# Stack operands by way of memory in six transfers, and a lap's saves behind the second half's rows

## The edit

The parts go to memory in two transfers, one for q and one for k; after these have landed, one transfer that repeats the k parts three times fills `k_stack`, and three that each repeat one q part fill `q_stack`. The memory copy has another order of its dimensions, and serves the exact pass as well. The writes of values, base, gate and xn stand behind the second half's rows and the x load. ACT waits for the new transfers ahead of `parts`, and no longer for those four writes.

```diff
-N_STACK_DMA = 2 * PARTS * PARTS
-N_SAVED = 4 + 2 * PARTS
+N_SAVED = 4
...
-        parts_dram = nc.dram_tensor("parts_scratch", (B, H, 2, PARTS, DH, S), BF16, kind="Internal").ap()
+        parts_dram = nc.dram_tensor("parts_scratch", (B, 2, PARTS, DH, H, S), BF16, kind="Internal").ap()
...
                     r = ring(sp, i, 1, RING_S)
+                    wait(sp, s_parts, i, 0)
+                    for c in range(2):
+                        sp.dma_start(parts_dram[i + 1][c:c + 1].rearrange("c p d h s -> (c d h) p s"),
+                                     parts[:, :, c * S:(c + 1) * S]).then_inc(s_operands.sem, 16)
+                    wait(sp, s_probs, i, 0)
+                    wait(sp, s_operands, i, 2)
+                    sp.dma_start(k_stack[0:STACK, bass.ds(r * (H * S), H * S)],
+                                 parts_dram[i + 1][1:2].rearrange("c p d h s -> c (p d) (h s)").broadcast_to([PARTS, PARTS * DH, H * S])
+                                 ).then_inc(s_stack.sem, 16)
                     for a in range(PARTS):
-                        for b in range(PARTS):
-                            r0 = (a * PARTS + b) * DH
-                            for dst, part, c0 in ((q_stack, a, 0), (k_stack, b, S)):
-                                if (a, b, c0) == (0, 0, 0):
-                                    wait(sp, s_parts, i, 0)
-                                    wait(sp, s_probs, i, 0)
-                                sp.dma_start(dst[r0:r0 + DH, bass.ds(r * (H * S), H * S)].rearrange("d (h s) -> d h s", h=H),
-                                             parts[:, part, c0:c0 + S]).then_inc(s_stack.sem, 16)
-                    rv = ring(sp, i, 1, RING_V)
-                    for p in range(PARTS):
-                        for c in range(2):
-                            sp.dma_start(parts_dram[i + 1][:, c:c + 1, p:p + 1].rearrange("h c p d s -> d (h c p) s"), parts[:, p, c * S:(c + 1) * S]).then_inc(s_saved.sem, 16)
-                    wait(sp, s_vparts, i, 0)
-                    sp.dma_start(value_dram[i + 1],
-                                 v_parts[:, bass.ds(rv, 1), :, :, :].rearrange("p r t h v -> p (r t h v)")).then_inc(s_saved.sem, 16)
-                    wait(sp, s_base, i, 0)
-                    wait(sp, s_gexp, i, 0)
-                    for kept, ring_buf in ((base_dram, base_r), (gate_dram, gate_r), (xn_dram, xn_r)):
-                        sp.dma_start(kept[i + 1], ring_buf[:, bass.ds(rv, 1), :, :].rearrange("p r t d -> p (r t d)")).then_inc(s_saved.sem, 16)
+                        sp.dma_start(q_stack[a * PARTS * DH:(a + 1) * PARTS * DH, bass.ds(r * (H * S), H * S)],
+                                     parts_dram[i + 1][0:1, a:a + 1].rearrange("c p d h s -> (c p) d (h s)").broadcast_to([PARTS, DH, H * S])
+                                     ).then_inc(s_stack.sem, 16)
                 rows(i, 3)
...
                     sp.dma_start(x_in[:, :, :], x_v[i + 3]).then_inc(s_x.sem, 16)
+                if on("front", prev(i)):
+                    rv = ring(sp, i, 1, RING_V)
+                    wait(sp, s_vparts, i, 0)
+                    sp.dma_start(value_dram[i + 1],
+                                 v_parts[:, bass.ds(rv, 1), :, :, :].rearrange("p r t h v -> p (r t h v)")).then_inc(s_saved.sem, 16)
+                    wait(sp, s_base, i, 0)
+                    wait(sp, s_gexp, i, 0)
+                    for kept, ring_buf in ((base_dram, base_r), (gate_dram, gate_r), (xn_dram, xn_r)):
+                        sp.dma_start(kept[i + 1], ring_buf[:, bass.ds(rv, 1), :, :].rearrange("p r t d -> p (r t d)")).then_inc(s_saved.sem, 16)
                 rows(i, 7)
...
-                        wait(act, s_stack, i, N_STACK_DMA * on("front", prev(i)))
-                        wait(act, s_saved, i, N_SAVED * on("front", prev(i)))
+                        wait(act, s_operands, i, 2 * on("front", prev(i)))
+                        wait(act, s_stack, i, N_STACK * on("front", prev(i)))
```

More of the change, by code:

```diff
@@ L311, in build @@
         s_parts = csig("s_parts", front())
-        s_stack = csig("s_stack", lambda i: N_STACK_DMA * on("front", prev(i)), 16, DMA_CREDIT)
+        s_operands = csig("s_operands", lambda i: 2 * on("front", prev(i)), 16, DMA_CREDIT)
+        s_stack = csig("s_stack", lambda i: N_STACK * on("front", prev(i)), 16, DMA_CREDIT)
         s_saved = csig("s_saved", lambda i: N_SAVED * on("front", prev(i)), 16, DMA_CREDIT)
@@ L475, in _ @@
         def _(sp):
-            for c in (s_out, s_stack, s_saved, s_attn_saved, *s_rows[0], *s_rows[1]):
+            for c in (s_out, s_operands, s_stack, s_saved, s_attn_saved, *s_rows[0], *s_rows[1]):
                 sp.sem_inc(c.sem, DMA_CREDIT)
@@ L565, in head @@
                 sp.dma_start(k_stack[0:STACK, 0:S],
-                             parts_dram[b][h:h + 1, 1:2].rearrange("h c p d s -> (h c) (p d) s").broadcast_to([PARTS, PARTS * DH, S])
+                             parts_dram[b][1:2, :, :, h:h + 1].rearrange("c p d h s -> (c h) (p d) s").broadcast_to([PARTS, PARTS * DH, S])
                              ).then_inc(x_sems["stack"], 16)
@@ L569, in head @@
                     sp.dma_start(q_stack[a * PARTS * DH:(a + 1) * PARTS * DH, 0:S],
-                                 parts_dram[b][h:h + 1, 0:1, a:a + 1].rearrange("h c p d s -> (h c p) d s").broadcast_to([PARTS, DH, S])
+                                 parts_dram[b][0:1, a:a + 1, :, h:h + 1].rearrange("c p d h s -> (c p h) d s").broadcast_to([PARTS, DH, S])
                                  ).then_inc(x_sems["stack"], 16)
```

## What the kernel has to compute

```python
xn = _layernorm(x)                                   # x: 32 x 256 x 128
q, k, v = heads(xn @ Wq + bq), heads(xn @ Wk + bk), heads(xn @ Wv + bv)
qn, kn = q / norm(q), k / norm(k)
scores = einsum('bhqd,bhkd->bhqk', qn, kn) / (sigmoid(xn.mean(axis=1) @ Wt + bt) + 0.5)
vals, idx = top_k(scores, 64)
attn = zeros.at[rows, idx].set(softmax(vals))
out = einsum('bhqk,bhkd->bhqd', attn, v) @ Wo + bo
gate = sigmoid(xn @ Wg + bg)
return x + gate * out + (1 - gate) * xn + einsum('bsi,oi->bso', xn, sign(weight))
```

## The kernel as it stood

| | |
|---|---|
| time, median of 3 | 2224.46 us (2223.6 to 2227.41) |
| profiled execution: time | 2225.89 us |
| profiled execution: span | 2223.6 us |
| mean granted TensorE clock | 0.849 |
| PE busy | 1637.8 us (74%) |
| DVE busy | 1683.0 us (76%) |
| ACT busy | 1523.6 us (69%) |
| POOL busy | 1523.4 us (69%) |
| DMA | 92.09 MB in 160423 packets |
| main queue's packets | 24.7% of 16 engines' span |

### Its profile

One profiled execution on the slowest core, in us unless ns is written; L12 is line 12 of the kernel. 1 busy time (PEld: TensorE's weight loads), 2 busy tenths in 40 slices (PEclk: granted clock), 3 DMA queues, 4 the chain that ended last, 5 costly groups with the idle time before them and its releaser, 6 DMA issues. The chain is left out here.

```text
span 2223.6 us, 71946 instructions
## 1 busy us (share of the span) xinstructions
PE 1637.8 (74%) x21931; PEld 1280.6 (58%) x21932; DVE 1683.0 (76%) x3821; ACT 1523.6 (69%) x2190; POOL 1523.4 (69%) x4121
## 2 busy tenths in 40 slices
PE   2356788888888888888888888888888787651111
PEld 1235666666666666666666666666667676540010
DVE  5222689888888888888888888888888898873333
ACT  2245688888888888888888888888888786551000
POOL 5465688887878888788787888888888787830000
PEclk9855999989989999999999998999989998755555
DMA  1433332222222222222222333233332300000000
GB/s 33 70 50 48 50 50 48 47 47 47 48 47 48 47 47 48 47 47 48 46 48 46 48 48 48 48 48 48 48 48 48 48 12 8 7 9 24 19 18 22
DMA packets 160423, 92.09 MB, mean 41 GB/s; under 512 B 11744, under 2 KB 160288, under 8 KB 160288
## 3 DMA queue, kind: packets, MB, share of 16 engines
q1 hardware_dynamic: 159200, 90.04, 24.7%
q10 hardware_dynamic: 1088, 0.52, 0.1%
HBM read 8.20 MB, written 40.63 MB: 22 GB/s over the span
## 5 line engine op out<-in xcount | busy, mean ns | idle before, releaser
L616 PE MATMUL slot<-q_stack,k_stack 128*128 (+1 forms) x5120 | 845.0, 302 | 268.0 <-DVE mask_d L1167 123.0
L831 ACT ACTIVATE mask_a<-slot 128x1024 bf16<-128x1024 f32 x768 | 763.3, 1024 | 217.7 <-PE slot L616 209.1
L616 PEld LDWEIGHTS slot<-q_stack,k_stack 128*128 (+1 forms) x5120 | 500.3, 104 | 497.7 <-issue 257.8
L1125 DVE MAX8 top<-p_sel 128x8 f32<-128x256 f32 x1024 | 387.4, 419 | 53.0 <-issue 49.3
L1167 DVE TENSOR_SCALAR mask_d<-slot 128x1024 bf16<-128x1024 f32 x256 | 310.7, 1214 | 152.2 <-PE slot L616 150.5
L647 PE MATMUL p_sel<-k_stack,q_stack 128*128 (+1 forms) x1024 | 276.1, 291 | 19.8 <-DVE top L1125 18.0
L650 PE MATMUL p_sel<-neg_ident,mask_d 128*128 128x128 bf16 x2048 | 279.1, 232 | 0.0
L627 PE MATMUL p_cnt<-half_bf,mask_a 128*128 128x1 bf16 x6144 | 232.6, 164 | 15.2 <-ACT mask_a L831 14.4
L627 PEld LDWEIGHTS p_cnt<-half_bf,mask_a 128*128 128x128 bf16 x6144 | 217.4, 97 | 28.6 <-ACT mask_a L831 16.5
L650 PEld LDWEIGHTS p_sel<-neg_ident,mask_d 128*128 128x128 bf16 x2048 | 211.7, 103 | 20.0
L667 PE MATMUL slot<-v_parts,p_hi 128*128 (+1 forms) x2048 | 160.0, 178 | 33.6 <-DVE p_lo L1184 16.8
(11 more groups left out here) (243 smaller groups left out, 3363.5 us busy)
## 6 DMA issues: line engine op xcount, KB each, us to landing
q_stack<-parts SPq DMA_DIRECT2D x288, 64.0 KB
k_stack<-parts SPq DMA_DIRECT2D x288, 64.0 KB
parts_scratch<-parts SPq DMA_DIRECT2D x192, 64.0 KB
value_scratch<-v_parts SPq DMA_DIRECT2D x32, 200.0 KB
q_stack<-thrT SPq DMA_DIRECT2D x320, 12.0 KB
x_in<-in_L_attn_x SPq DMA_DIRECT2D x32, 128.0 KB, 2.2
base_scratch<-base_r SPq DMA_DIRECT2D x32, 128.0 KB
gate_scratch<-gate_r SPq DMA_DIRECT2D x32, 128.0 KB
```

Source lines behind the costliest of these rows:

```text
L616: mm = pe.matmul(slot[SLOT[st]][:, hh * 512 + kt * S:hh * 512 + (kt + 1) * S], operand(k_stack, st, h, kt * P, P), operand(q_stack, st, h, ...
L831: act.activation(mask_a[j][:, :, :, :].rearrange("p a t s -> p (a t s)"), slot[SLOT[C[j]]][:, :], ACT.Sign).then_inc(s_mask[j].sem, 1)
L1125: ins = dve.max(top8[gp // 4][:, qt, hp, :], p_sel[:, qt * S:(qt + 1) * S])
```

## Timing with the edit

The kernel now needs 5.0% less time.

The changed kernel takes 2112.19 us (median of 4 runs, 2110.72 to 2114.05) against 2224.03 us before (4 runs, 2223.19 to 2227.41): the ratio is 0.9495, with a 95% interval of 0.9478 to 0.9511.

A forecast was written before the change was run, and what follows sets the result against it. No engine was full (DVE fullest, 1171 of 1340 us); PE's wait for late threshold rows held the lap. Saving 2.3 to 2.6 us about 34 times gave 80 us, less a little: 2148 us, range 2115 to 2190.

The forecast's parts named there:

- That the wait goes: Second half of each lap: threshold rows issued at 1018.1 us, landing near 1020.5, before PE wants them at 1021.2.
- Why they landed late: Rows' landing before the change: 4.5 us from issue to PE's release against 2.2, excess read as packets of writes just ahead.
- The gain of a lap: Steady loop: PE's wait for the second half's threshold rows goes, saving 2.3 to 2.6 us a lap.
- a share for other waits: Steady loop: other waits take part of the gain, since DVE has at most 7 us a lap to give; a little off.
- the slower matmuls after the stall: PE after its wait: eight matmuls take 1.67 us against 1.04, which would come back.
- The sum: Whole run: 2.3 to 2.6 us a lap, about 34 times, gives 80 us, less a little; 2148 us predicted.
- the long one: Whole run before the change: one wait of 13.7 us among PE's 35 for threshold rows, left out of the lap's average.
- The way to the other side: Stack's wide memory reads spread badly over 16 DMA engines, delaying rows: 3 us a lap more, about 2320 us; slower 0.07.

## Review

### Why the prediction was right in its direction and too small

**The main cause.** Before, PE stood idle once a lap because the thresholds of the second half had not landed in the stack: 52.4 us in 1210 us of the loop, 2.45 us a lap. They were issued 1.4 us after they were ready, and then stood behind ten writes to memory, six of the parts and four of values, base, gate and xn, that the DMA engines had not yet worked off, since the eighteen direct stack transfers, 57 GB/s for some 20 us of the lap, had held these writes up. With the stack's new route by way of memory alone the kernel took 2124.51 us against 2222.15, a lap fell from 56.59 to 53.21 us, and this wait was gone from the loop; that is 98 of the 112 us. With only the last four of these moved behind the thresholds it took 2160.48 us, and 0.5 us a lap of the wait stayed although the thresholds were issued 0.19 us after they were ready. With both it took 2112.19 us. Either half alone takes away most of the wait, so their gains, 98 and 62 us, do not add up.

**That the wait goes: right.** I forecast that the thresholds would be issued at once and land before PE wants them. They are issued 0.19 us after ACT's copy, and PE's wait for them in the loop is nil.

**Why they landed late: right in part, with the reason missing.** I put the 4.5 us from issue to PE's release, against 2.2 us of an x load, down to the packets of the writes issued just ahead. Those packets were there: before, the engines were still working on the four writes until about 1022.6, 3.2 us after the thresholds' issue at 1019.42. What I missed is why. With the same four writes, 584 KB, directly ahead of the thresholds in the changed kernel, where the engines were free, issue to release took 2.57 us; with 28 KB in their place, 2.58 us. So these writes delay nothing unless something holds them up first, and that was the stack's transfers. With these transfers left direct but all ten writes put behind the thresholds, the DMA share had fallen to 0.04 when the thresholds were issued and the wait was gone. That kernel took 2209.56 us all the same: the x load came some 1.7 us a lap late, and in ten of 24 laps of its traced execution PE stood idle about 5 us as a load of the kernel's code began. With the stack filled from memory in eighteen small transfers the engines were busy with them just as long, until about 1020, when the thresholds were issued, but no writes stood behind them, and the wait was gone too, at 2130.03 us. So it is the writes queued between the stack's transfers and the thresholds that made the thresholds land late.

The issue counted as well: holding the thresholds back by four issues in the changed kernel cost 1.9 to 2.0 us of waiting a lap and 85 us in all (2197.1 against 2112.19). For the old wait an estimate can be made from the lap of the kernel before that is shown: PE, released at 1023.89 after 2.65 us, wanted the thresholds at 1021.24, and an issue at 1019.42 with 2.57 us to release gives 1021.99. That is 0.8 of the 2.65 us; the other 1.9 us is the late landing. No run took the two apart.

**The gain of a lap, forecast as 2.3 to 2.6 us: the step that failed. It is 3.34.** The forecast was PE's wait and no more, less a share for other waits, and other waits took none. DVE's wait for PE's scores, the better measure of the lap, fell, in 1210 us each, from 102.8 us to 36.1 us; with 1210/56.59 = 21.4 and 1210/53.26 = 22.7 laps, that is from 4.8 to 1.6 us a lap, which is 3.2 of the 3.34:

```profile
DVE mask_d L1167 <- PE slot L616: 102.8, 66, 4.9
```

```profile
DVE mask_d L1169 <- PE slot L618: 36.1, 72, 1.0
```

PE's own wait gives 2.45 of that. The rest goes with the clock. Right after the old wait the granted clock of TensorE was 0.57 over 4 us, mostly its lower level of 1.2 GHz (1024 to 1028 of the kernel before; the third number from the end is the clock):

```profile
1024.00:1028.00 4.00, 3.93 (x29) 2.79 (x29) 3.33 (x5) 2.16 (x3) 4.00 (x7) 0.57 0.22 70
```

After the change the clock is full at that place, and 0.97 instead of 0.93 over the loop; PE is busy 48.1 us a lap instead of 49.2 for the same work. Where only the four writes were moved, it was 0.50 from 1044 to 1047 after a wait of 0.57 us. In the kernels that keep or bring back a wait a lap costs 0.8 to 1.2 us more, against the changed kernel, than the wait itself: 1.29 for 0.51 with only the four writes moved, 3.05 for 1.88 and 3.05 for 2.01 with the thresholds issued late. That the clock is the whole of this was not tested apart. The prediction named the slower matmuls after the stall and said that they would come back, but put nothing for them in the sum. The Trainium skill, page "TensorE: Matmul & The Clock Gate", section "Part 1: The HAM clock gate (the "warmup" mystery)", says that the clock passes half or all of its pulses by how busy the array has been; the low stretch behind the idle PE agrees.

**The sum.** I multiplied by 34 waits, all but the long one, which before add up to 84.7 us. Of these 25 waits, 59.2 us, lie in the 24 full laps, and the laps gave 80.1 us: 21 us more, the lap's gain again. The other nine, 25.4 us, lie ahead of and behind these laps, and there the change gave 31.7 us, 6 more. The rest of the miss, 9 us, I took off without a row for it: 84.7 became 80, and 80 became 76.

Ahead of the laps, in the fill, it is not the thresholds alone. Few stages run there, and the queue's 24 issues stood in front of the next x load: it went out at 64.11 us before and 51.79 after. DVE's wait for x in the first 300 us fell from 29.0 to 13.2 us, and PE's for thresholds from 33.5 to 17.8. At the 8th x load the change had gained 23.3 us, the new stack route alone 18.5, the moved writes alone 9.2. The stretch behind the last x load gave 13.0 us more, and the exact pass took 4.7 back, where PE's wait for its operands from memory rose from 83.5 to 89.2 us in 4 times. I had no term for the x load or the exact pass.

**The way to the other side: its premise held, its price did not.** I feared that the wide reads would be spread badly over the DMA engines. They are (kernel after, 14 us of its stack reads):

```profile
1043.00:1057.00 14.00, 12.58 (x179) 9.88 (x177) 13.18 (x30) 13.38 (x19) 12.56 (x40) 1.00 0.19 79
```

A share of 0.19 is three engines of 16. But those three work at 79 GB/s together, and are done about 1058, just before the next thresholds are issued at 1058.77. The Trainium skill, page "DMA: Bandwidth & Descriptors", section "Rules for kernel authors", states that a leading broadcast of c copies confines a transfer to at most c engines; here c is 3, and the trace agrees. With eighteen transfers of eight rows in place of the broadcasts the share was 0.50, eight of 16, but the rate no higher, 66 GB/s.

### What to carry to other kernels

When a small urgent transfer lands late, measure two gaps: from its data being ready to its issue, and from its issue to its landing. Put the second beside the DMA share in the microseconds before it, since the DMA engines may still be working off what a queue has long issued; look at packets and bytes there to see whose they are. To price a stall on TensorE, read the waits of the fullest engine and the clock after the stall, not TensorE's wait alone. Where a stall has no releaser, look at the instruction queue in the same microseconds. And count the fill and the drain by themselves, since a queue's issue time that a full loop hides stands in the open there.

### What the runs showed of the hardware

- Bytes that go through memory can be cheaper for the DMA engines than a direct copy, if the transfers are wide. The direct stack transfers, eight rows each in pieces of 512 B, moved 57 GB/s at a share of 0.62. Four broadcasts from memory in rows of 8 KB moved 79 GB/s at 0.19, 4.5 times as much for each busy engine; eighteen transfers of eight such rows from memory moved 66 GB/s at 0.50, only 1.4 times as much. So most of the factor comes with the shape of the transfers and not with the route or the row size. The Trainium skill, page "DMA: Bandwidth & Descriptors", section "Why small descriptors are slow (HBM only)", says that on-chip to on-chip transfers don't pay the penalty of small descriptors. No run here has a direct transfer with long rows, so none tests it.
- 584 KB of wide writes issued in 2.2 us ahead of a small transfer did not delay it where the engines were free (2.57 us against 2.58). The same writes behind a backlog were still being worked off 3.2 us after the small transfer was issued. With the four writes out of the way, 1.2 MB of direct transfers were worked off at 57 GB/s until some 8 us after the last of them was given to the queue (issued before 1031.84, done about 1040).
- The issue of an eight-row transfer took the queue 0.64 us with rows of 512 B and 0.29 us with rows of 8 KB.
- With the transfers left as they were but all ten writes behind the thresholds, the queue that the profile calls instruction began a series of nine packets of 16 KB in ten of 24 laps, and PE stood idle about 5 us each time; from 400 to 1600 us of the kernel before it moved nothing.
